# Second attention: GpSimd's order of work per head, with the normalisation moved to it from VectorE

## What was changed

VectorE no longer multiplies by the reciprocals; GpSimd does. GpSimd's order in a step becomes: the next head's matrix, that multiplication, its piece of routing, the value split. The two inverses (a reciprocal square root and what hangs on it) go one step later, from heads 4 and 7 to 5 and 8. For the last batch, routing behind the last head stays as it was.

```diff
--- before.py
+++ after.py
@@ -900,6 +900,7 @@
 
             return t[:, 0:2 * WD].rearrange("p (i c) -> p i c", c=WD)
 
+        sums = out_sum[:, :].rearrange("p (i c) -> p i c", c=PV)
         sa_heads = sa[:, :].rearrange("p (i h c) -> p h i c", h=H, c=DH)
 
         with nc.Block() as block:
@@ -995,6 +996,16 @@
                     pool.wait_ge(v_parts_ready, 3 * k + 2)
                     pool.tensor_tensor(parts[:, :, 2, :], rest, parts[:, :, 1, :], ALU.subtract)\
                         .then_inc(v_parts_ready, 1)
+
+                def normalise(b, h):
+                    k = H * b + h
+                    j = h % 2
+                    pool.wait_ge(recips_ready, k + 1)
+                    when(pool, saT_ps, b)
+                    pool.sem_inc(passed, 1)
+                    pool.tensor_tensor(sa_heads[:, h, :, :],
+                                      sums[:, :, 0:DH], recip[:, :].unsqueeze(2).to_broadcast([P, B, DH]),
+                                      ALU.mult).then_inc(out_ready, 1)
 
                 def bias_x2T(g):
                     pool.wait_ge(c_ready, 5)
@@ -1056,14 +1067,19 @@
                 def step(b, h, nxt, last, this, older):
                     if nxt:
                         load_head(*before(b, h, -1))
+                    if older:
+                        normalise(*before(b, h, 2))
+                    if this and not (isinstance(b, int) and b == 0):
+                        route(b - 1, h)
+                    if nxt:
                         split_values(*before(b, h, -1))
 
                 def route(g, h):
                     if h == 2:
                         bias_x2T(g)
-                    if h == 4:
+                    if h == 5:
                         inverse(g, 0)
-                    if h == 7:
+                    if h == 8:
                         inverse(g, 1)
                     if h == 10:
                         make_rows(g)
@@ -1074,9 +1090,13 @@
                         scatter(g, range(3, 6))
                     if h == 15:
                         scatter(g, range(6, 8))
+
+                def route_alone(g, h):
+                    if isinstance(g, int) and g == NG - 1:
+                        route(g, h)
                 load_head(0, 0)
                 split_values(0, 0)
-                steps(step, route)(pool)
+                steps(step, route_alone)(pool)
 
                 pool.wait_ge(pads_ready, 2)
                 for e in range(E):
@@ -1337,8 +1357,6 @@
                                              in1=leadT[j][g][:, :], op0=ALU.mult, op1=ALU.subtract)\
                        .then_inc(rest_ready[g], 1)
 
-                sums = out_sum[:, :].rearrange("p (i c) -> p i c", c=PV)
-
                 def sum_parts(b, h):
                     k = H * b + h
                     j = h % 2
@@ -1353,15 +1371,6 @@
                     dve.wait_ge(out_summed, k + 1)
                     when(dve, out_ready, k)
                     dve.reciprocal(recip[:, :], sums[:, :, DH]).then_inc(recips_ready, 1)
-
-                def normalise(b, h):
-                    k = H * b + h
-                    j = h % 2
-                    dve.wait_ge(recips_ready, k + 1)
-                    when(dve, saT_ps, b)
-                    dve.tensor_tensor(sa_heads[:, h, :, :],
-                                      sums[:, :, 0:DH], recip[:, :].unsqueeze(2).to_broadcast([P, B, DH]),
-                                      ALU.mult).then_inc(out_ready, 1)
 
                 def step(b, h, nxt, last, this, older):
                     last_step = before(b, h, 1)
@@ -1376,8 +1385,6 @@
                         invert_sums(*older_step)
                     if last:
                         take_rest(*last_step, 1)
-                    if older:
-                        normalise(*older_step)
                     if last:
                         take_rest(*last_step, 2)
                     if this:
```

## The program it belongs to

```python
y = jnp.einsum('bnd,hde->bhne', x, Wkqv) + bkqv[None, :, None, :]
k, q, v = y[..., :Dm], y[..., Dm:2 * Dm], y[..., 2 * Dm:]
A = jnp.einsum('bhnd,bhmd->bhnm', q, k) / jnp.sqrt(jnp.float32(Dm))
A = jnp.where(mask[None, None], A, -jnp.inf)      # mask = tril
A = jax.nn.softmax(A, axis=-1)
sa = jnp.einsum('bhnm,bhmd->bnhd', A, v).reshape(Bm, Nm, Dm)
return sa @ Wp + bp
```

```python
d2 = jnp.sum(xs * xs, axis=-1, keepdims=True) + jnp.sum(centroid * centroid, axis=-1)[None, :] - 2.0 * (xs @ centroid.T)
dist = jnp.sqrt(jnp.maximum(d2, 1e-12))
w, sel = jax.lax.top_k(dist, K)
```

## The kernel as it stood

| what | value |
|---|---|
| median of 3 runs | 2636.83 us (2634.38 to 2637.87) |
| the profiled execution | 2637.61 us, its span 2635.8 us |
| TensorE (matmuls), share of the span | 83% |
| VectorE | 69% |
| ScalarE | 60% |
| GpSimd | 41% |
| one head's value split on GpSimd, from 1304.91 to 1306.30 us | 1.4 us |
| one inverse on GpSimd, from 1327.62 to 1329.81 us | 2.2 us |
| granted TensorE clock, 1304.4 to 1309.3 us | 0.95 |
| granted TensorE clock, 1378.0 to 1388.0 us | 0.83 |

### One profiled run, no edit

One profiled execution on the slowest core, in us unless ns is written; L12 is line 12 of the kernel. 1 busy time (PEld: TensorE's weight loads), 2 busy tenths in 40 slices (PEclk: granted clock), 3 DMA queues, 4 the chain that ended last, 5 costly groups with the idle time before them and its releaser, 6 DMA issues. The chain is left out here.

```text
span 2635.8 us, 65692 instructions
## 1 busy us (share of the span) xinstructions
PE 2196.4 (83%) x16512; PEld 1627.7 (62%) x16513; DVE 1826.1 (69%) x6004; ACT 1578.3 (60%) x4002; POOL 1093.1 (41%) x2301
## 2 busy tenths in 40 slices
PE   5999999997988888888888888798798894799970
PEld 3777776765756555555555565565565563799970
DVE  6888888844867677676676676676676674466658
ACT  2555555554866566566566575575575672566665
POOL 5666666642233333333333333333333334455542
PEclk9999999988999999999999999999999997899995
DMA  1000000001000000000000000000200000122225
GB/s 31 25 24 20 22 24 24 24 11 45 2 10 9 9 7 9 9 7 8 10 7 6 13 4 9 13 4 9 85 4 9 11 7 23 53 60 59 60 72 160
DMA packets 79511, 65.69 MB, mean 25 GB/s; under 512 B 10220, under 2 KB 74360, under 8 KB 78858
## 3 DMA queue, kind: packets, MB, share of 16 engines
q1 hardware_dynamic: 70652, 46.75, 6.0%
q0 software_dynamic: 8704, 17.39, 2.0%
HBM read 33.61 MB, written 22.62 MB: 21 GB/s over the span
## 5 line engine op out<-in xcount | busy, mean ns | idle before, releaser
L1336 DVE SCALAR_TENSOR_TENSOR restT<-ps_t,leadT 128x512 f16<-128x512 f32 (+1 forms) x768 | 459.1, 598 | 150.3 <-ACT leadT L1270 77.9
L1270 ACT ACTIVATE leadT<-ps_t 128x512 f16<-128x512 f32 (+1 forms) x768 | 400.9, 522 | 211.3 <-PE ps_t L1136 210.4
L1119 PE MATMUL ps_s<-xT_all,qm 128*128 (+2 forms) x1024 | 495.5, 566 | 2.1 <-ACT qm L1251 0.8
L1136 PEld LDWEIGHTS ps_t<-ident,p 128*128 128x128 f32 x2560 | 329.6, 145 | 237.9 <-issue 170.8
L1110 PE MATMUL ps_qm<-xT_all,m_head 128*128 (+1 forms) x512 | 292.0, 654 | 209.0 <-POOL m_head L977 208.7
L1136 PE MATMUL ps_t<-ident,p 128*128 128x128 f32 x2560 | 420.8, 280 | 16.6 <-DVE restT L1336 15.8
L989 POOL CAST v_parts<-v_all 128x36 bf16 (+1 forms) x256 | 57.3, 224 | 906.0 <-PE ps_o L1150 906.0
L1326 DVE CUSTOM_DVE_ANT_0 ps_s<-ps_s,mask 128x512 f32<-128x512 f32 (+1 forms) x512 | 320.1, 625 | 68.4 <-PE ps_s L1119 63.8
L1326 DVE CUSTOM_DVE_ANT_0 ps_low<-ps_low,mask 128x256 f32<-128x256 f32 (+1 forms) x512 | 175.3, 384 | 275.4 <-PE ps_low L1119 266.0
L1261 ACT ACTIVATE p<-ps_s,neg_max 128x512 f32<-128x512 f32 (+1 forms) x512 | 323.9, 633 | 65.2 <-DVE neg_max L1326 55.4
L1251 ACT ACTIVATE qm<-ps_qm,mb_all 128x512 f32<-128x512 f32 x256 | 176.1, 688 | 296.8 <-PE ps_qm L1110 296.8
(11 more groups left out here) (228 smaller groups left out, 4383.7 us busy)
## 6 DMA issues: line engine op xcount, KB each, us to landing
row_in<-rows_dram SPq DMA_DIRECT2D x136, 64.5 KB, 1.8
y<-results SPq DMA_DIRECT2D x32, 256.0 KB, 3.3
xT<-in_xT SPq DMA_DIRECT2D x32, 128.0 KB, 2.1
xres<-in_xT SPq DMA_DIRECT2D x32, 128.0 KB, 2.1
xT_all<-x2T SPq DMA_DIRECT2D x32, 128.0 KB, 2.0
x_all<-rows SPq DMA_DIRECT2D x16, 256.0 KB, 2.6
out_x<-x SPq DMA_DIRECT2D x16, 256.0 KB, 2.2
xT_all<-in_wide SPq DMA_DIRECT2D x1, 2760.0 KB
```

The lines of the kernel that those rows point to most:

```text
L1119: mm = pe.matmul(ps_s[n], qm[j][:, n * P:(n + 1) * P], xT_all[:, bass.ds(b * S, (n + 1) * P)], start=True, stop=True)
L1136: mm = pe.transpose(ps_t[g][:, at + n * P:at + (n + 1) * P], probs[i][:, n * P:(n + 1) * P], ident[:, :])
L1270: act.activation(leadT[j][g][:, :], ps_t[g][:, 0:width[g]], ACT.Copy, scale=RAISE)\
L1336: dve.scalar_tensor_tensor(out=restT[j][g][:, :], in0=ps_t[g][:, 0:width[g]], scalar=RAISE, in1=leadT[j][g][:, :], op0=ALU.mult, op1=ALU.s ...
```

## Forecast, written ahead of the run

The prediction took TensorE's 261 us wait for GpSimd's matrix copy as what the change could remove. Less 40 us for late scatters (221), less 15 for clock, loop jumps and VectorE routing: 206 us gained, 2431 us, range 2395 to 2485.

## Measured

Change in run time: -8.4%.

The changed kernel takes 2416.28 us (median of 4 runs, 2411.76 to 2424.28) against 2637.35 us of the kernel before on the same chip, ratio 0.916 (95% interval 0.9124 to 0.9196). That is 221 us less; 2431 us had been forecast, with a range from 2395 to 2485.

A forecast was written before the change was run, and what follows sets the result against it.

The forecast's parts named there:

- routing fits in the idle stretch ahead of the split: GpSimd, second attention: bias, two inverses (about 2.2 us each) and rows fit the 2.7 us before the split, costing nothing.
- three scatters don't quite fit: GpSimd: scatters take about 4.2 us, making split and next copy 1.3 us late twice a batch; some 40 us remain.
- VectorE had nothing to gain: Taking the 0.18 us normalisation from VectorE brings almost nothing: it stands ahead of an idle 0.32 us ending with ScalarE.
- the wait was summed twice: TensorE's wait for the m_head copy: 208.7 us plus 52.6 us of "issue" before the same instruction, 261 us in all.
- the clock: Late scatters still slow TensorE's clock (0.83 of full); with loop jumps and VectorE's routing work, 15 us taken off.
- the price of the multiplication's place: GpSimd: normalisation between copy and routing, starting about 2.3 us after the previous split began; no separate cost named.
- the strongest way to a slower kernel: Split, behind reciprocals and routing, falls 3 us behind in six routing steps a batch, copy too: 2680 us; slower 0.02.

## Review

### Why the prediction was right, and where its steps missed

**The main cause.** Before the change, GpSimd copied the matrix of the next head only after routing, and routing only started after the value split, which waits for the previous head's last product. TensorE waited 208.7 us for that copy; with the change it waited 38.3 us. The kernel before, with nothing changed but the copy made two heads ahead and in front of routing, took 2387.4 us instead of 2637.6, more than the whole gain of the change (221 us). With routing left where it was and only the multiplication moved to GpSimd, it took 2635.3 us. So the main cause is the place of one 0.29 us copy on GpSimd, an engine that was busy for 41% of the span.

The Trainium skill (Perfetto Trace Analysis, Per-instruction lifecycle) says that ScalarE, VectorE and GpSimd take their instructions strictly in order. By that rule the copy could not pass the scatters in front of it. The trace agrees: the copy starts when the third scatter ends (1381.74 and 0.96 us), while TensorE stands idle for 3.92 us.

```profile
1381.74 0.96 POOL L1052 DMA_INDIRECT rows_dram<-rows,slot_idx  x1 [0.30 <-issue]
1382.70 0.30 POOL L977 COPY m_head<-m_all 128x128 f32<-128x128 f32 x1
```

In what follows a step is the time from one head's value split on GpSimd to the next, and its length is a mean over batches 2 to 14.

**Right: routing fits in the idle stretch ahead of the split.** The forecast was that bias, inverses and rows would cost nothing there. The four steps in which they had delayed a copy fell from 25.28 to 19.10 us a batch, to 4.70 to 4.83 us each, as long as the steps of heads 1 and 9 (4.73 and 4.75 us). The steps of heads 2 and 10, where the bias and the rows stand now, did not change (5.14 and 4.93 us before, 5.13 and 4.93 us after). An inverse fits closely: GpSimd is idle for 0.30 us ahead of the split behind it.

**Right in total: three scatters don't quite fit.** It was forecast that they would make the next copy about 1.3 us late, twice a batch, and leave some 40 us of waits. (Its own figures, 4.2 us of scatters in a room of 2.7 us, give 1.5 us.) The two steps were not alike: TensorE's waits behind them were 1.53 and 0.88 us in the batch looked at, and 38.3 us were left in all. With the scatters alone put back behind the split, the kernel took 2551.5 us.

**Right: VectorE had nothing to gain.** The 0.18 us multiplication ran while VectorE would have waited for ScalarE anyway. Moving it alone gave a ratio of 0.9988 (0.9967 to 1.001).

**Wrong: the wait was summed twice.** The forecast added 52.6 us of "issue" idle before the same instruction to the 208.7 us of waits. The 52.6 us belong to TensorE's weight loads, the 208.7 us to its matmuls, and these are two rows of the same engine. From 600 to 2270 us before the change, the weight loads stood idle for 181.5 and 52.6 us ahead of this instruction, in 90 + 16 stretches, and the matmuls for 208.7 us in 103:

```profile
PE ps_qm L1110 <- POOL m_head L977: 208.7, 103, 6.6
PEld ps_qm L1110 <- POOL m_head L977: 181.5, 90, 6.9
...
PEld ps_qm L1110 <- issue: 52.6, 16, 4.1
```

Of the 52.6 us, 51.6 lie in the steps of head 15, where the matmuls wait for 51.7 us. There both rows show one stretch:

```profile
1393.59 0.50 PEld L1110 LDWEIGHTS ps_qm<-xT_all,m_head 128*128 128x128 f32 x2 [4.12 <-issue]
```

```profile
1393.59 1.22 PE L1110 MATMUL ps_qm<-xT_all,m_head 128*128 x1 [3.89 <-POOL m_head L977]
```

So 170.4 us of waits went (208.7 less 38.3), not 221.

**Wrong: the clock.** The forecast was that late scatters would still slow TensorE's clock, and took 15 us off for this, for the loop's jumps and for VectorE's routing work. But the clock came back in the changed kernel: the granted clock went from 0.96 to 0.99 over the second attention, and the same matmuls were busy for 1279.4 instead of 1341.9 us, 62.5 us less. To three places the granted clock was 0.957 and 0.995; the lost shares of 1584 and 1361 us are 68 and 7 us of full speed, an estimate by which nearly all of the 62.5 us is the clock. The first matmuls behind an idle stretch of 3.92 us ran at 0.57 of the full clock, those behind one of 1.53 us at 1.00. The Trainium skill (TensorE: Matmul & The Clock Gate, HAM oscillation) describes a kernel that pays anew for a throttled clock after each long wait; the trace before agrees with its 0.57 behind 3.92 us, and the one after with 0.58 behind its single wait of 4.24 us.

The measured sum for the second attention is 170.4 us of waits and 62.5 us of matmul time, less 9.9 us by which TensorE's other idle time grew (its idle time in all fell from 242.1 to 81.6 us, by 160.5 us). That makes 223 us. The forecast of 206 us was near by luck: the 52.6 us counted twice and the 62.5 us of clock left out nearly cancelled.

**Missed: the price of the multiplication's place.** The prediction weighed the move on VectorE's side alone ("almost nothing"). It did let routing start only behind the multiplication, 2.3 us into the step, so the wait is inside its 40 us, but it did not see that this place costs anything. On GpSimd the multiplication waits for the reciprocals, and everything behind it waits as well: 0.95 us ahead of three scatters that have no room to spare. With the multiplication back on VectorE, TensorE's waits for the copy were 15.8 us instead of 38.3. The step of head 13, the first with three scatters, took 7.08 us, 5.74 us with the multiplication back on VectorE (2396.0 us), and 6.04 us with it on GpSimd but behind routing (2394.8 us). In the other steps GpSimd has slack, and the same wait, 175.7 us in total, costs next to nothing. So the change gained some 20 us less than its order of work allowed.

**Did not come: the strongest way to a slower kernel.** It was that the split would fall 3 us behind in each routing step and the copy with it. The split was late only in the scatter steps; behind the bias, the inverses and the rows GpSimd was still idle for 0.30 to 1.84 us ahead of it. A late split alone costs little: in the kernel with the copy two heads ahead, the split behind the first three scatters came late too, and that step took 5.75 us, GpSimd's own time for it, against 10.56 us with the copy behind the scatters.

### What to carry to other kernels

On an engine that works in order, look for the short instruction that another engine waits for and put it ahead of everything that can be late; better still, make it one round early if a second buffer is there already. Then ask of every instruction that waits whether what stands behind it has slack: the wait for the reciprocals cost next to nothing in front of 1 to 2 us of work, and 1.3 us in front of three scatters. When the waits of TensorE are summed, take matmuls or weight loads, not both, and add the matmul time that a slow clock cost behind them.

### What the runs showed of the hardware

- TensorE's shorter matmul time, nearly all of it the clock, was more than a quarter of the gain: 62.5 of 223 us. An idle stretch of 3.92 us was followed by a granted clock of 0.57 (1383 to 1387 us before), one of 1.53 us by 1.00 (1381.6 to 1385.5 us after).
- Three indirect DMAs hold GpSimd for about 3.6 us (1376.31 to 1379.93), with 0.38 to 0.65 us of idle time ahead of the first. Each lasts 0.95 to 1.09 us and has 0.30 us before it that nothing in the profile explains.
- In the step of head 0, VectorE stands for 3.05 us with no releaser, and for about 3 us 12 times in the stage (35.4 us in all):

```profile
1393.21 0.69 DVE L1356 SCALAR_TENSOR_TENSOR restT<-ps_t,leadT 128x512 f16<-128x512 f32 x1 [3.05 <-issue]
```

  The loop of 13 rounds jumps back 12 times. That I take for the cause, but no run tested it. The step takes 6.97 us after the change. With the copy two heads ahead it took 5.88 us, though VectorE's waits of that kind were still there, so they do not set its length alone:

```profile
DVE restT L1338 <- issue: 32.6, 12, 2.9
```
